# Earlier weight and x requests, and the last value projections chunk by chunk, in an attention block in fp32

**Profiler page.** One profiled execution on the slowest core, in us unless ns is written; L12 is line 12 of the kernel. 1 busy time (PEld: TensorE's weight loads), 2 busy tenths in 40 slices (PEclk: granted clock), 3 DMA queues, 4 the chain that ended last, 5 costly groups with the idle time before them and its releaser, 6 DMA issues.

```text
span 3156.8 us, 40264 instructions
## 1 busy us (share of the span) xinstructions
PE 2947.6 (93%) x12864; PEld 2388.4 (76%) x12864; DVE 2015.6 (64%) x2581; ACT 1472.3 (47%) x2126; POOL 1902.5 (60%) x1130
## 2 busy tenths in 40 slices
PE   5899899898999999999999999989989999998996
PEld 4678787787877878878777777878778787787875
DVE  6575766657666575766657667576665756666562
ACT  4354544535445454544535445444454544535352
POOL 4565656656666475665657557565665756646564
PEclk9899999999999999999999999999999999999998
DMA  6768767677777767868677686776777778686765
GB/s 235 236 208 247 254 216 257 224 233 256 227 259 228 247 217 246 282 194 276 210 235 269 214 281 212 244 256 224 248 238 238 235 237 268 208 278 204 240 227 171
DMA packets 265782, 747.99 MB, mean 237 GB/s; under 512 B 18720, under 2 KB 18720, under 8 KB 257312
## 3 DMA queue, kind: packets, MB, share of 16 engines
q1 hardware_dynamic: 130320, 477.16, 48.2%
q10 hardware_dynamic: 135312, 268.46, 24.9%
HBM read 437.27 MB, written 308.28 MB: 236 GB/s over the span
## 4 chain that ended last, share of the span: by engine, by line
PE 54%; DMA 23%; issue 8%; DVE 6%; POOL 5%; ACT 2%; SPq 1%; ACTq 1%; DVEq 0%; POOLq 0%
PE ring L770 27%; DMA turned<-squares_dram 20%; PE attended L770 13%; PE bank L770 13%; POOL turned L397 4%; DVE y_lo L607 2%; DVE neg_max L612 1%; DMA squares_dram<-blocks 1%; DVE blocks L620 1%; ACT turned_hi L482 1%; DMA out_dram<-rows 1%; DVE bn L579 1%; POOL probs L391 1%; SPq L293 1%; ACT y_hi L461 1%
## 5 line engine op out<-in xcount | busy, mean ns | idle before, releaser
L397 POOL TENSOR_TENSOR turned<-turned,turned_hi 128x1024 fp32r<-128x1024 f32 x512 | 1229.8, 2431 | 107.7 <-ACT turned_hi L482 106.8
L391 POOL TENSOR_SCALAR probs<-probs,row_scale 128x1024 f32<-128x1024 f32 x512 | 576.6, 1128 | 1101.0 <-DVE row_scale L616 1100.5
L476 ACT ACTIVATE probs<-bank,neg_max 128x1024 f32<-128x1024 f32 x512 | 572.3, 1118 | 1081.5 <-DVE neg_max L612 1053.4
L770 PE MATMUL ring<-y_hi,w_now 128*128 128x512 f32 x3072 | 974.7, 392 | 19.3 <-DVE y_lo L607 9.1
L612 DVE TENSOR_REDUCE neg_max<-bank 128x1 f32<-128x1024 f32 x512 | 609.8, 1216 | 202.5 <-PE bank L770 191.7
L770 PEld LDWEIGHTS ring<-y_hi,w_now 128*128 128x128 f32 x3072 | 580.4, 189 | 146.0 <-issue 14.8
L482 ACT ACTIVATE turned_hi<-turned 128x1024 fp32r<-128x1024 f32 x512 | 519.7, 1052 | 360.3 <-DMA turned<-squares_dram 360.2
L620 DVE STREAM_TRANSPOSE blocks<-probs 128x1024 f32<-128x1024 f32 x512 | 632.2, 1236 | 77.7 <-DMA squares_dram<-blocks 65.1
L770 PE MATMUL ring<-y_lo,w_now 128*128 128x512 f32 x1536 | 600.2, 391 | 0.0
L770 PE MATMUL bank<-k_hi,q_hi 128*128 128x512 f32 x1024 | 422.8, 413 | 85.4 <-ACT probs L476 72.5
L770 PE MATMUL attended<-turned_hi,v_hi 128*128 128x512 f32 x1024 | 414.4, 405 | 85.4 <-POOL turned L397 84.9
(11 more groups left out here) (57 smaller groups left out, 2602.7 us busy)
## 6 DMA issues: line engine op xcount, KB each, us to landing
squares_dram<-blocks SPq DMA_DIRECT2D x512, 512.0 KB, 8.1
turned<-squares_dram ACTq DMA_DIRECT2D x256, 1024.0 KB, 10.2
w_now<-w_split_dram SPq DMA_DIRECT2D x62, 1536.0 KB, 13.2
x_in<-x_dram SPq DMA_DIRECT2D x64, 512.0 KB, 8.0
rows<-x_dram SPq DMA_DIRECT2D x128, 256.0 KB, 5.6
out_dram<-rows SPq DMA_DIRECT2D x128, 256.0 KB, 8.9
w_split_dram<-w_now SPq DMA_DIRECT2D x2, 1536.0 KB, 8.9
blocks<-w_qkv_dram SPq DMA_DIRECT2D x2, 768.0 KB, 8.2
```

Of the source, the lines that this page charges most:

```text
L391: pool.tensor_scalar(probs[:, t, :], probs[:, t, :], row_scale[:, t:t + 1], 1.0, ALU.mult, ALU.mult).then_inc(probs_ready, 1)
L397: pool.tensor_tensor(turned[:, :, pair, :], turned[:, :, pair, :].bitcast(F32), turned_hi[:, :, pair, :].bitcast(F32), ALU.subtract).then_ ...
L476: act.activation(probs[:, t, :], scores_of(t), ACT.Exp, bias=neg_max[:, t:t + 1], accum_out=row_sum[:, t:t + 1]).then_inc(exp_ready, 1)
L770: done = nc.tensor.matmul(psum, left, right, start=(m == 0), stop=(m == final))
```

**Timings so far.**

- time, median of 3 runs: 3161.84 us (3160.06 to 3174.36)
- profiled execution: its time, its span: 3158.57 us, 3156.8 us
- busy: TensorE, VectorE, GpSimd, ScalarE: 93%, 64%, 60%, 47%
- chain of work that ended last: TensorE 54%, DMA 23% (20% `turned` coming back)
- TensorE waited in all: attend for `turned` from GpSimd, scores for `probs` from ScalarE: 84.9 us (72 times), 72.5 us (20 times)
- granted clock: mean, and from 960 to 980 us: 0.979, 0.83
- `turned`, request to landing in one batch (786 to 981 us): least, median, most: 5.5, 10.8, 14.1 us

**Task.**

```python
y = (x - mean(x)) / sqrt(var(x) + 1e-5) * gn_weight + gn_bias   # statistics over the whole batch element
q, k, v = split(y.T @ qkv_w.T + qkv_b)                          # 4 heads of 128 each
o = softmax(q @ k.T / sqrt(128)) @ v
out = x + (o @ out_w.T + out_b).T
```

**Change tried.** SyncE asks for weights and for x in the middle of a step, when the scores of the unit two ahead are done, and before that unit's save instead of after it; all four chunks of x are asked for in step 1, the third weights in step 2 instead of step 1. In step 4 the two value projections of the last head run together, chunk of channels by chunk, into two banks of the ring; after each chunk but the last, TensorE signals that this chunk of y is used, and ScalarE waits for that chunk by chunk before it writes y_hi. At the start, y of the first batch comes before the split of the second head's weights, and the third weights are asked for before the saves of units 1 and 2.

```diff
--- before.py
+++ after.py
@@ -200,6 +200,8 @@
         dve_turn = sem("dve_turn")
         pool_turn = sem("pool_turn")
         act_turn = sem("act_turn")
+        y_used = sem("y_used")
+        sp_turn = sem("sp_turn")
 
         staged = [blocks[:, :, :, :].rearrange("p g c n -> p (g c n)")[:, 0:PIECE],
                   blocks[:, :, :, :].rearrange("p g c n -> p (g c n)")[:, PIECE:2 * PIECE],
@@ -297,29 +299,25 @@
 
             sp.wait_ge(blocks_ready, TILES)
             save_blocks(0)
-            for n in (1, 2):
-                sp.wait_ge(blocks_ready, TILES * (n + 1))
-                save_blocks(n)
-            sp.wait_ge(w_saved, 4 * DMA_DONE)
-            sp.wait_ge(w_loaded[0], DMA_DONE)
-            sp.wait_ge(w_loaded[1], DMA_DONE)
-
             def load_weights(h, free_at):
                 sp.wait_ge(ring_ready, free_at)
                 sp.dma_start(w_now[:, h % 2, :, :].rearrange("p a n -> p (a n)").bitcast(F32),
                              w_split[h % HEADS].rearrange("p a n -> p (a n)").bitcast(F32)
                              ).then_inc(w_loaded[h % 2], DMA_DONE)
 
+            sp.wait_ge(w_saved, 4 * DMA_DONE)
+            sp.wait_ge(w_loaded[0], DMA_DONE)
+            sp.wait_ge(w_loaded[1], DMA_DONE)
+            load_weights(2, FIRST.count(("q", 0, 1)))
+            for n in (1, 2):
+                sp.wait_ge(blocks_ready, TILES * (n + 1))
+                save_blocks(n)
+
             def batch(b, last):
                 place = batch_place(b, last)
 
                 def load_x(c):
                     sp.dma_start(x_in[:, c, :], x[b + 1, c * P:(c + 1) * P, :]).then_inc(x_loaded[c], DMA_DONE)
-
-                if not last:
-                    sp.wait_ge(y_ready, CC * (b + 1))
-                    load_x(0)
-                    load_x(1)
 
                 def store(m, half):
                     sp.wait_ge(rows_ready, 2 * CC * b + CC * half + m + 1)
@@ -336,25 +334,29 @@
                             store(m, 0)
                         for m in range(CC):
                             load_rows(m, 0)
+
                     if n + AHEAD < UNITS or not last:
-                        sp.wait_ge(blocks_ready, TILES * UNITS * b + TILES * (n + AHEAD + 1))
-                        save_blocks(n + AHEAD)
+                        sp.wait_ge(scores_ready, TILES * UNITS * b + TILES * (n + AHEAD + 1))
+                        sp.sem_inc(sp_turn, 1)
                     if n == 1 and not last:
-                        load_x(2)
-                        load_x(3)
-                    if n == 1:
+                        sp.wait_ge(y_ready, CC * (b + 1))
+                        for c in range(CC):
+                            load_x(c)
+                    if n == 2:
                         load_weights(3, place.count(("vt", 1, 1)))
                     if n in (3, 5) and not last:
                         load_weights((n + 5) // 2, place.count(("vt", (n + 1) // 2, 1)))
                     if n == 7 and not last:
                         load_weights(2, place.count(("vt", NEXT, 1)))
+                    if n + AHEAD < UNITS or not last:
+                        sp.wait_ge(blocks_ready, TILES * UNITS * b + TILES * (n + AHEAD + 1))
+                        save_blocks(n + AHEAD)
                 for m in range(CC):
                     store(m, 1)
                 if not last:
                     for m in range(CC):
                         load_rows(m, 1)
 
-            load_weights(2, START_N)
             with sp.Fori(0, BATCHES - 1) as b:
                 batch(b, False)
             batch(BATCHES - 1, True)
@@ -497,10 +499,9 @@
                 act.activation(in_query_order(o_hi, n), in_block_order(attended[:, :]), ACT.Copy).then_inc(o_hi_ready, 1)
 
             weights(0)
-            weights(1)
             for c in range(CC):
                 y_part(0, c)
-            for i in range(2, HEADS + 1):
+            for i in range(1, HEADS + 1):
                 weights(i)
             act.wait_ge(q_bias_scaled, 1)
             for result in (("k", 0, 0), ("k", 0, 1), ("q", 0, 0)):
@@ -558,8 +559,13 @@
                     for result in split:
                         high(place, result)
                     if s == 4 and not last:
-                        act.wait_ge(ring_ready, place.count(("vt", 3, 1)))
                         for c in range(CC):
+                            if c < CC - 1:
+                                act.wait_ge(y_used, (CC - 1) * b + c + 1)
+                                act.sem_inc(act_turn, 1)
+                            else:
+                                act.wait_ge(ring_ready, place.count(("vt", 3, 1)))
+                                act.sem_inc(act_turn, 1)
                             y_part(b + 1, c)
 
             with act.Fori(0, BATCHES - 1) as b:
@@ -663,9 +669,9 @@
             whole_mean(0, FIRST)
             whole_variance(0, FIRST)
             weights(0)
-            weights(1)
             for c in range(CC):
                 y_part(0, c)
+            weights(1)
             weights(2)
             for result in (("k", 0, 0), ("k", 0, 1), ("q", 0, 0)):
                 finish(FIRST, result)
@@ -876,6 +882,18 @@
                         pe.wait_ge(attended_free, UNITS * b + UNITS + h)
                     run(place, result)
 
+                def last_values():
+
+                    both = ("vt", 3, 0), ("vt", 3, 1)
+                    pe.wait_ge(ring_free, place.count(both[1]) - RING)
+                    for c in range(CC):
+                        for result in both:
+                            done = project_y(psum_of(place, result), 3, V, result[2], PASSES * c, PASSES * (c + 1))
+                            if c == CC - 1:
+                                done.then_inc(ring_ready, 1)
+                        if c < CC - 1:
+                            done.then_inc(y_used, 1)
+
                 def attend_pairs(n, i):
                     if i == 0:
                         pe.wait_ge(attended_free, UNITS * b + n + 1)
@@ -905,8 +923,12 @@
                     if s + AHEAD < UNITS or not last:
                         scores(UNITS * b + s + AHEAD, 2)
                         scores(UNITS * b + s + AHEAD, 3)
-                    for result in results:
-                        fill(result)
+                    if s == 4 and not last:
+                        fill(results.pop(0))
+                        last_values()
+                    else:
+                        for result in results:
+                            fill(result)
                     if s < UNITS:
                         attend_pairs(s, 0)
                         if s + AHEAD + 1 < UNITS or not last:
```

**Outcome.** Run time went up by 2.3%.

The changed kernel takes 3244.72 us (median of 4 runs, 3232.86 to 3245.88) where the kernel before takes 3168.1 (median of 4, 3160.06 to 3176.66): the medians are 77 us apart, and the ratio of the means is 1.0233, with a 95% interval of 1.0192 to 1.0274. The profiled execution took 3245.88 us, its span 3243.8 us; it is compared with the profiled execution of the kernel before, 3158.57 us. Of all runs told of here, one of the ten of e1 ran in a slow state (granted clock 0.749, 3683.75 us), and its ratio leaves it out.

A forecast was written before the change was run, and what follows sets the result against it. The prediction took TensorE, busy for 93% of the span, to bound the kernel. It summed 40 us from the batches and some 7 us at the start to 47 us, forecasting 3115 us, range 3070 to 3160.

The forecast's parts named there:

- the one large gap of a batch: TensorE, where y is replaced: attend waits 1.68 us for low parts of probabilities, next scores start 4.15 us late.
- The gap stands behind a half of `turned` that the weights delay: Second half, requested just before the 1.5 MB weights, landed after 14.1 us where 10.8 is the median; y_hi follows it.
- y_hi starts about 3 us sooner: At the y replacement, the half should land about 3 us sooner, and y_hi start near 959 instead of 962.27.
- both brakes: At the gap: VectorE's transposes until about 961, vt results about 1 us later; GpSimd's low parts slow y_lo, hold attend.
- 3.5 us a batch saved, 40 us in all: Saving around the y replacement: 3.5 us in 15 batches, 52 us, of which three quarters, 40 us, were taken.
- The sum: Whole kernel: 40 us from the batches and some 7 us at the start, 47 us, giving 3115 us.
- the three terms that were counted: Per batch: 2 us of the gap, 1 us of slow clock, 0.5 us of small waits in steps with weight loads.
- the 1 us of slow clock: TensorE's granted clock, which falls with the gap (0.83 from 960 to 980 us): 1 us a batch saved.
- the small waits outside the gap: Small waits in the steps with weight loads: 0.5 us a batch saved.
- 1 us in four steps, about 3180 us: Slower case: mid-step weights and x delay turned halves of steps 1, 2, 3, 5 and saves; 60 us less 40; slower 0.09.
- The chunk order does little: At the y replacement, chunk order itself does little, since ScalarE, not TensorE, comes last to y_hi.
- The start gives some 7 us: Kernel start: y before the second weights and the earlier third weights give some 7 us.

The follow-up runs named there:

- e1: The changed kernel with only the weight requests put back behind the save of the step, third weights back in step 1; 3151.42 us, 0.9942 of the kernel before.

**Why the prediction was wrong.**

The main cause of the outcome: the weights, 1.5 MB a head, are now asked for about 3 us behind the second half of `turned` in the odd steps 3 and 7. That half then takes 14.2 us to land instead of 11.2 (step 3) and 13.9 instead of 9.2 (step 7), and ScalarE, which takes its instructions in order, has k_hi and q_hi queued behind it. TensorE waits for the low parts of q at the end of step 3 and of k in step 7: its waits for low parts of q and k are 112.6 us in all where they were 13.1. With the weight requests alone put back behind the saves the kernel took 3151.42 us, with nothing but the weights moved 3275.81; before the change it took 3168, after it 3244.72.

Point by point:

- *TensorE bounds the kernel, and the one large gap of a batch is where y is replaced.* Right: 6.2 us in the batch that was read, 6.7 in the mean of 15, ending in scores that wait for an exponential.
- *The gap stands behind a half of `turned` that the weights delay; moved away, y_hi starts about 3 us sooner.* The first link holds: in step 4 after the change ScalarE found the half there when it came to it, 9.0 us after its request, and went on to y_hi without waiting. The second hardly paid. The gap went from 6.24 to 5.96 us in the batch that was read, and from 6.7 to 5.95 in the mean, not down by 2. y_hi began at 978.76, but VectorE was busy with its transposes until it began y_lo at 982.60, and its four y_lo took 9.42 us instead of 7.26: they ran for 7.1 us beside GpSimd's normalising and low parts (to 989.75), where before they shared 3.8 us with them (963.44 to 967.22). The prediction named both brakes and gave them too little.
- *3.5 us a batch saved, 40 us in all.* This is the step that failed. The sum took the collision out of step 4 and put no price on where the same 1.5 MB would go: 3.5 us a batch were counted where the collision had been, and nothing where it came to be. What came was some 6.6 us a batch of waits for q and k (99.5 us over 15 batches). Of the three terms that were counted, the gap gave 0.75 us instead of 2; the 1 us of slow clock turned into a loss, 27.6 us more of busy time, 1.8 us a batch; the small waits outside the gap fell by some 1 us instead of 0.5 (an estimate: what is left of the waits for `turned` and `probs` without the gaps and without the wait at the very end).
- *It would end slower if the requests in mid-step delay the turned halves; 1 us in four steps, about 3180 us.* The late half was the mechanism that decided, and slower was given a chance of 0.09. The steps were not quite those named: in the batch that was read the half took 9.3 us in step 1 (9.8 before), 13.9 in step 2 (12.0), 14.2 in step 3 (11.2) and 13.9 in step 7 (9.2), which was not on the list, while in step 5 ScalarE did not wait for it. Its size was off by a factor of two (4 us a batch, against 6.6 us of waits and 1.8 us of slower matmuls), because the price was put on the halves alone and not on what stands behind them. The trace of the kernel before had ScalarE's order in plain sight: in an odd step, second k_hi and q_hi come after the half, so that what a late half holds back is not only attend, which uses it, but the next scores and, in step 7, the output projection. With k_hi and q_hi put ahead of the late half in the two steps, and nothing else altered, the kernel took 3117.16 us: the half came as late as ever, and all but 12.8 us of the waits for q and k were gone.
- *The chunk order does little.* Right: alone it gave 3165.41 us, a ratio of 1.000 (0.9979 to 1.0021).
- *The start gives some 7 us.* Right, if a little small: the single wait of 7.0 us for weights at the start is gone, the first projection starts at 19.98 instead of 21.06 us, and the scores behind the first replacement of y start at 192.03 instead of 201.19. All but the weights' place together, start, x and chunks, gave 0.6% (3151.42 against 3167.6). In the profile of that run the lead is 9.7 us behind the first replacement of y and 9.0 behind the last, so it is made in the first batch; x was not tried alone.

That the half is late through the weights' bytes is shown: with the same requests at the same place, but 48 KB instead of 1.5 MB each, the half landed after 11.0 us and the kernel took 3114.08 us. The requests come from two engines, SyncE and ScalarE, on two queues, and that does not keep them apart. The Trainium skill says so on the page "DMA: Bandwidth & Descriptors", section "Issuing engines are not separate DMA queues": transfers run on the same 16 DMA engines and interleave, whichever engine began them. The 3.2 us between 11.0 and 14.2 agree with it.

Step 5, also odd, did not suffer: there the weights were asked for at 999.23, 4.8 us behind the half (994.41), and ScalarE went through its high parts from 1001.46 on without a wait for the half. Whether the longer distance is the reason was not tried.

That the kernel with k_hi and q_hi first came out at 3117.16 us, next to the forecast of 3115, is luck and does not bear out the sum: its gap where y is replaced is still 5.9 us a batch.

**What to carry to other kernels.**

When a transfer is moved off a collision, find the next transfer that it will meet, and price the move by who waits for that one, in the order of the engine that takes it: everything behind it in that engine's program waits too, even work whose data are there already. Before a large prefetch is moved, move independent work ahead of the instruction that waits for the DMA: here k_hi and q_hi ahead of the late half, in two of eight steps, turned 77 us of loss into 50 us of gain. An earlier start is worth little if the next engine is still busy, or then works beside another that holds it up: y_hi came early, and the gap behind it shrank by 0.75 us a batch.

**What the runs showed of the hardware that was not expected.**

- VectorE's four y_lo took 9.42 us in the changed kernel, with 7.1 us beside GpSimd's work, and 7.26 us before, with 3.8 us beside it. The two GpSimd low parts of that stretch took 6.64 us where the pair before it took 4.79.
- Gaps of TensorE cost more than their length here. With 59.4 us of new idle time the same matmuls took 27.6 us longer, at a mean granted clock of 0.971 instead of 0.979; with k_hi and q_hi put first, TensorE's busy time fell to 2931.1 us, 16.5 us below that of the kernel before, at a mean granted clock of 0.985.
